# Scores by rows for the maximum and by columns for the probabilities, without transposes

## The chip, the core and the metric

The kernel runs on one core of one Trainium2 chip. The metric is device time in microseconds (us) of one launch. A core has five engines with a queue each: PE (TensorE, matmuls and the transposes that go through it), DVE (VectorE), ACT (ScalarE), POOL (GpSimd) and SP (SyncE), which here issues every DMA. Each engine works through its queue in order and waits on semaphores; a DMA runs beside them once it is issued.

## The reference

One transformer layer over 16 graphs of 512 nodes, model width 384, 8 heads of width 48, inner width 1536, all in float32:

```python
q = split_heads(x @ wq + bq); k = split_heads(x @ wk + bk); v = split_heads(x @ wv + bv)
scores = jnp.einsum('bhqd,bhkd->bhqk', q, k) * scaling
scores = scores + attn_bias[:, None, :, :]
attn = jax.nn.softmax(scores, axis=-1)
ctx = jnp.einsum('bhij,bhjd->bhid', attn, v)
ctx = ctx.transpose(0, 2, 1, 3).reshape(b, n, d)
x = _rmsnorm(x + (ctx @ wo + bo), alpha1, gamma1)
ff = jax.nn.silu(x @ w1 + b1) @ w2 + b2
x = _rmsnorm(x + ff, alpha2, gamma2)
```

The result is `layernorm(x_in + x)`. `attn_bias` is the weighted adjacency `adj`, a matrix of its own for each graph (1 MB); it is not symmetric, since the weights are drawn for each entry.

## The kernel before

**Splitting.** Each float32 operand of a matmul is split in a high part (rounded to PE's format fp32r) and a low part (the rest), and a product is the sum of high x high, high x low and low x high.

**Two phases.** `attention_phase` goes through the 16 batches (graphs) and writes the unnormalised context to DRAM, `feed_forward_phase` goes through them again. Each engine's order is written out by hand in its own `batch(b)`; batches 1 to 14 (1 to 12 on SP) run in a hardware loop. A function call names the batch, the head `h` and the tile of 128 queries `qt` or keys `kt`.

**Projections.** `project` makes one of three 128-row tiles of q or k (`q0`, `k0`, ... `k2`) in a bank of `ps_g`, with nine matmuls; ACT makes the high half (`project_hi`, L816), DVE the low half (`project_lo`, L1062), in a staging buffer. Heads are 48 wide and cross tiles, so SP then copies the rows of each head from the staging buffer to where the head's operand lies: `stack_projection` (L519), one DMA for each part and piece. The pieces of a tile count on two semaphores, "first" for the first head of the tile and "rest" for the others. Tile 1 holds 16 rows of head 2 (first) and heads 3, 4 and 16 rows of head 5 (rest).

**Scores.** `scores(b, h)` (L1368, L1375) multiplies queries as rows by keys as columns, 512 keys wide, for four query tiles into four banks `ps_s`: one matmul over 128 rows (q high 48, q high 48, q low 32 against k high, k low, k high 32) and one over the 16 rows left. These four short ones run side by side in different row groups, for which POOL copies 16 to 32 rows seven times per head (`copy_tails`, L694 to L704).

**Softmax.** `logits` (DVE, L1090) adds the adjacency, negates and takes the row's minimum as the negative maximum; `exponent` (ACT, L839) is exp with that maximum as the bias of each row. The probabilities have queries on partitions, but the product with v needs keys there: `transpose_probs` (PE, L1383) transposes four 128x128 squares into `ps_t`; `pT_high` (ACT, L846) and `pT_low` (DVE, L1097) copy them out as high and low. `attend` (L1396) multiplies v by them, eight matmuls per head; v has a ones column, so that the sum of the exponentials comes with it. `stage_context` (ACT, L243) and `store_context` (SP, L248) bring the result to DRAM.

**Adjacency.** `adj_first` and `adj_s` are two buffers of 1 MB; the adjacency of the next batch is loaded into both, in halves (L497).

**The seam.** In the last batch POOL splits five of six pieces of w1 (`split_w1`) and adds constants to x; the last piece follows behind the seam. PE does the output projection of batch 0 where the projections of a next batch would stand.

## Time and profile before

| | us |
|---|---|
| median of 3 runs | 1906.2 (1905.65 to 1906.47) |
| profiled execution, span | 1904.6 |
| attention phase, up to the first matmul of the feed-forward phase | 988.5 |
| feed-forward phase | 916 |

| engine | busy over the span | busy in 460 to 520 us |
|---|---|---|
| PE | 1882.6 (99%) | 59.83 of 60 |
| DVE | 1331.1 (70%) | 46.56 |
| ACT | 1144.8 (60%) | 46.88 |
| POOL | 1134.4 (60%) | 31.96 |

The span leaves out what lies around the program, so that the median stands 1.6 us above it. The granted clock of PE is at its full level throughout (mean 0.999). The busy time of PE counts a matmul to its modelled end, so neighbouring ones overlap: from start to start is what a matmul costs in a row of them. SP's queue has no busy time on the page; its timeline shows how long each issue takes.

### The profile page before, as it was taken

The page shows a single profiled execution, that of the slowest core. Times are in us where ns is not written, and L with a number is a line of the kernel's source. Part 1 is how long each engine was busy: PE and PEld are TensorE (multiplying, and loading weights), DVE is VectorE, ACT ScalarE, POOL GpSimd, SP SyncE. Part 2 cuts the span into 40 slices and gives each one's busy share as a digit, 9 for nine tenths or more (in the row PEclk, how much of TensorE's full clock was granted, in tenths as well). Part 3 has the DMA queues.
Part 4 walks back from the last instruction along what each step waited for, and adds up shares of the span by engine and source line. Part 5 has one row for each costly group of instructions (what it writes and reads, how often), then busy time and mean ns, then how long its engine had stood idle before and what let it go on. Part 6 is the DMA issues. An engine that isn't in the chain of part 4 may idle for free. (4 is left out here: it accounts for less than half of the span.)

```text
span 1904.6 us, 39547 instructions
## 1 busy us (share of the span) xinstructions
PE 1882.6 (99%) x10336; PEld 1601.8 (84%) x10336; DVE 1331.1 (70%) x2583; ACT 1144.8 (60%) x2059; POOL 1134.4 (60%) x1735
## 2 busy tenths in 40 slices
PE   7999999999999999999999999999999999999998
PEld 6777787777777777777779999999999999999997
DVE  6777777777777777777887565665565665566644
ACT  5777777777777777877784444433444433444432
POOL 4655544655446554556687766676766667656653
PEclk9999999999999999999999999999999999999999
DMA  5545554455454554565552222211222211222101
GB/s 163 155 132 158 151 148 132 136 152 156 131 150 134 151 158 125 146 176 154 153 157 93 89 88 88 86 51 43 84 88 88 86 45 49 84 88 88 40 19 42
DMA packets 118474, 212.26 MB, mean 111 GB/s; under 512 B 19488, under 2 KB 48672, under 8 KB 116512
## 3 DMA queue, kind: packets, MB, share of 16 engines
q1 hardware_dynamic: 118432, 211.77, 36.9%
q8 instruction: 18, 0.29, 0.1%
q14 instruction: 24, 0.20, 0.0%
HBM read 106.83 MB, written 41.94 MB: 78 GB/s over the span
## 5 line engine op out<-in xcount | busy, mean ns | idle before, releaser
L1097 DVE TENSOR_TENSOR pT_lo<-ps_t,pT_hi 128x512 fp32r<-128x512 f32 x512 | 349.2, 688 | 96.0 <-ACT pT_hi L846 94.6
L846 ACT ACTIVATE pT_hi<-ps_t 128x512 fp32r<-128x512 f32 x512 | 303.5, 596 | 140.5 <-PE ps_t L1383 136.5
L839 ACT ACTIVATE probs<-probs,neg_max 128x512 f32<-128x512 f32 x512 | 357.6, 721 | 33.0 <-DVE neg_max L1090 32.0
L1383 PE MATMUL ps_t<-ident,probs 128*128 128x128 f32 x2048 | 311.1, 276 | 5.7 <-DVE pT_lo L1097 3.6
L1383 PEld LDWEIGHTS ps_t<-ident,probs 128*128 128x128 f32 x2048 | 241.8, 140 | 89.2 <-issue 30.8
L1090 DVE CUSTOM_DVE_ANT_0 probs<-ps_s,adj_s 128x512 f32<-128x512 f32 x424 | 278.9, 684 | 53.2 <-PE ps_s L1375 24.3
L1908 DVE TENSOR_TENSOR h_lo<-hidden,h_hi 128x512 fp32r<-128x512 f32 x192 | 168.4, 879 | 163.8 <-ACT h_hi L1812 163.6
L698 POOL CAST tails<-k_wide 16x512 fp32r<-16x512 f32 x384 | 234.9, 612 | 50.5
L2017 PE MATMUL ps_y<-w_hi,h_hi 128*128 128x384 f32 x768 | 257.9, 336 | 0.0
L2017 PE MATMUL ps_y<-w_hi,h_lo 128*128 128x384 f32 x768 | 256.8, 334 | 0.0
L2017 PE MATMUL ps_y<-w_lo,h_hi 128*128 128x384 f32 x768 | 256.8, 334 | 0.0
L694 POOL CAST k_wide<-k_wide 32x512 fp32r<-32x512 f32 x128 | 78.5, 613 | 289.4 <-DMA k_wide<-weights_hi 271.1
L1973 PE MATMUL ps_h<-in_hi,weights_hi 128*128 128x512 f32 x576 | 225.3, 391 | 0.3 <-PEq L366 0.3
L1973 PE MATMUL ps_h<-in_hi,weights_lo 128*128 128x512 f32 x576 | 224.9, 391 | 0.0
L1973 PE MATMUL ps_h<-in_lo,weights_hi 128*128 128x512 f32 x576 | 224.0, 389 | 0.0
L1396 PE MATMUL ps_g<-pT_hi,v_s 128*112 128x512 f32 x512 | 221.5, 433 | 0.1
L1804 ACT ACTIVATE hidden<-ps_h,b_c 128x512 f32<-128x512 f32 x192 | 131.9, 687 | 135.7 <-PE ps_h L1973 135.4
L1790 ACT ACTIVATE squares<-y 128x384 bf16<-128x384 f32 x64 | 33.6, 525 | 289.0 <-DVE y L1855 289.0
L1396 PE MATMUL ps_g<-pT_lo,v_s 128*112 128x512 f32 x512 | 201.6, 394 | 0.0
L1368 PE MATMUL ps_s<-k_wide,q_wide 128*128 128x512 f32 x512 | 150.2, 414 | 0.8 <-DVE neg_max L1090 0.8
L704 POOL CAST q_tails<-tails 16x128 fp32r<-16x128 f32 x384 | 111.3, 290 | 56.8 <-DMA q_wide<-wo_hi 4.4
L2017 PEld LDWEIGHTS ps_y<-w_lo,h_hi 128*128 128x128 f32 x768 | 144.2, 188 | 0.0
(120 smaller groups left out, 4012.4 us busy)
## 6 DMA issues: line engine op xcount, KB each, us to landing
ctx_dram<-ctx_stage SPq DMA_DIRECT2D x128, 224.0 KB
ctx_raw<-ctx_dram SPq DMA_DIRECT2D x15, 1792.0 KB, 7.4
k_wide<-weights_hi SPq DMA_DIRECT2D x188, 96.0 KB, 2.4
q_wide<-weights_lo SPq DMA_DIRECT2D x188, 96.0 KB, 2.3
adj_first<-in_adj SPq DMA_DIRECT2D x30, 512.0 KB, 6.7
adj_s<-in_adj SPq DMA_DIRECT2D x30, 512.0 KB, 6.5
rows<-in_x SPq DMA_DIRECT2D x16, 768.0 KB, 6.1
z<-in_x SPq DMA_DIRECT2D x16, 768.0 KB, 4.6
```

What stands on the lines that cost most here:

```text
L698: pool.tensor_copy(tail(tails, g)[:, h, :], wide_of["k"][TAIL:DH, h, :]).then_inc(tails_copied, 1)
L839: nc.scalar.activation(probs[:, at, :], probs[:, at, :], ACT.Exp, scale=-1.0, bias=neg_max[:, at:at + 1]).then_inc(exp_done, 1)
L846: nc.scalar.activation(pT_hi[:, h % 2, qt, :, :], ps_t[qt % 2][:, :].rearrange("p (k i) -> p k i", k=TT), ACT.Copy)\
L1090: nc.vector.tensor_tensor_reduce(out=probs[:, at, :], in0=ps_s[qt][:, :], in1=rows, scale=-1.0, scalar=BIG, op0=ALU.add, op1=ALU.min, accu ...
L1097: nc.vector.tensor_tensor(pT_lo[:, h % 2, qt, :, :].rearrange("p k i -> p (k i)"), ps_t[qt % 2][:, :], pT_hi[:, h % 2, qt, :, :].rearrange ...
L1368: nc.tensor.matmul(ps_s[qt][:, :], lhsT=wide_of["q"][:, h, toks], rhs=wide_of["k"][:, h, :], start=True, stop=False)
L1383: last = nc.tensor.transpose(ps_t[qt % 2][:, kt * P:(kt + 1) * P], probs[:, ring(h, qt), kt * P:(kt + 1) * P], ident[:, :])
L1396: last = nc.tensor.matmul(out, lhsT=v_head, rhs=pT[:, :, kt, :], start=(kt == 0 and part == 0), stop=(kt == TT - 1 and part == 1))
L1804: nc.scalar.activation(hidden[:, j % BUFS, :], ps_h[j % BUFS][:, :], ACT.Silu, bias=b1_c[:, j:j + 1]).then_inc(hidden_ready, 1)
L1908: nc.vector.tensor_tensor(h_lo[:, j, :], hidden[:, j % BUFS, :], h_hi[:, j, :].bitcast(FP32), ALU.subtract).then_inc(h_lo_done, 1)
L1973: last = nc.tensor.matmul(out_ps, lhsT=lhsT, rhs=rhs, start=(n == 0), stop=(n == 3 * len(pairs) - 1))
L2017: end = nc.tensor.matmul(ps_y[t % 2][:, 0:D], lhsT=lhsT, rhs=rhs, start=(n == 0), stop=(n == 3 * JT - 1))
```

## The change

**Rows and columns.** Scores are computed twice. `row_scores` makes a coarse product, high x high and low x high, with queries on partitions; DVE adds adj and takes the maximum (`row_maximum`, L970 of the changed kernel) and keeps only that. The query tile takes every fourth token, `q_rows[0:PAIR, h, qt:N:TT]`, so that the four maxima of a partition belong to four neighbouring tokens. SP relays them (`relay_maximum`, L516), 128 partitions of 16 bytes, into row 96 of the head's q operand. `column_scores` then makes the full product with keys on partitions, two matmuls per key tile; row 96 of k is ones, so the negative maximum is added by the matmul itself. DVE adds the transposed adjacency `adjT`, a new input, for two key tiles at once (`add_adj`, L984), ACT takes exp of two tiles (`exponent`) and copies two tiles to the high half (`probs_high`), and POOL makes the low halves, a tile at a time (`probs_low`, L684). `attend` takes these without a transpose.

**What goes.** The transposes, `pT_high`, `pT_low`, the tail copies of POOL, the second copy of adj.

**Stacking.** q is stacked high, low (2 parts), k high, high and low (3 parts), from 56 to 50 DMAs per batch. adj and adjT are loaded in four pieces each. Some uses of the two shared banks change places. Three pieces of w1 instead of one are split behind the seam.

```diff
-STACKS = {"q": [(HIGH, 0, 0, DH), (HIGH, DH, 0, DH), (LOW, 2 * DH, 0, TAIL), (LOW, None, TAIL, DH)],
-          "k": [(HIGH, 0, 0, DH), (LOW, DH, 0, DH)]}
+STACKS = {"q": [("q", HIGH, 0), ("q", LOW, DH)], "k": [("k1", HIGH, 0), ("k1", HIGH, DH), ("k2", LOW, 0)]}
...
+            def relay_maximum(b, h):
+
+                wait_apart(sp, max_done, score_no(b, h, TT - 1), consts_loaded)
+                sp.dma_start(q_rows[MAX_ROW:MAX_ROW + 1, h, :].bitcast(FP32), neg_max[:, h % 4, :])\
+                    .then_inc(max_relayed[h % 2], DMA)
...
+            def probs_low(b, h, *kts):
+                for kt in kts:
+                    wait_apart(pool, p_hi_done, pair_no(b, h, kt // 2), consts_ready)
+
+                    wait_past(pool, pv_ready, H * b + h - 1)
+                    pool.tensor_tensor(p_lo[:, h % 2, kt, :], probs[:, h % 2, kt, :], p_hi[:, h % 2, kt, :].bitcast(FP32),
+                                       ALU.subtract).then_inc(p_lo_done, 1)
...
+                    both = probs[:, h % 2, 2 * pair:2 * pair + 2, :]
+                    wait_apart(act, logits_ready, pair_no(b, h, pair), consts_ready)
+                    nc.scalar.activation(both, both, ACT.Exp).then_inc(exp_done, 1)
...
+                    wait_apart(dve, max_done, score_no(b, h, qt) - 1, consts_loaded)
+                    nc.vector.tensor_tensor_reduce(out=row_logits[:, :], in0=ps_r[qt % 2][:, :],
+                                                   in1=adj_s[:, qt, :], scale=-1.0, scalar=BIG,
+                                                   op0=ALU.add, op1=ALU.min,
+                                                   accum_out=neg_max[:, h % 4, qt:qt + 1]).then_inc(max_done, 1)
...
+                    wait_past(dve, p_lo_done, score_no(b, h, 2 * pair + 1) - 2 * TT)
+                    nc.vector.tensor_tensor(probs[:, h % 2, kts, :], ps_pair[pair][:, :, :], adjT_s[:, kts, :],
+                                            ALU.add).then_inc(logits_ready, 1)
...
-            def scores(b, h):
...
-            def transpose_probs(b, h, qt):
...
+            def row_scores(b, h, *qts):
+                for qt in qts:
+                    if qt == 0:
+                        for t, *_ in pieces_of_head(h):
+                            for kind in "qk":
+                                wait_stacked(pe, kind, t, is_rest(t, h), b)
+
+                    wait_past(pe, max_done, score_no(b, h, qt) - 2)
+                    nc.tensor.matmul(ps_r[qt % 2][:, :], lhsT=q_rows[0:PAIR, h, qt:N:TT],
+                                     rhs=k1_rows[0:PAIR, h, :], start=True, stop=True).then_inc(rows_ready, 1)
+
+            def column_scores(b, h, *kts):
+                for kt in kts:
+                    if kt == 0:
+                        pe.wait_ge(max_relayed[h % 2], DMA * (H // 2 * b + h // 2 + 1))
+
+                    wait_past(pe, logits_ready, pair_no(b, h, kt // 2) - TT // 2)
+                    toks = slice(kt * P, (kt + 1) * P)
+                    nc.tensor.matmul(ps_c[kt], lhsT=k1_rows[0:MAX_ROW + 1, h, toks],
+                                     rhs=q_rows[0:MAX_ROW + 1, h, :], start=True, stop=False)
+                    nc.tensor.matmul(ps_c[kt], lhsT=k2_rows[0:PAIR, h, toks],
+                                     rhs=q_rows[0:PAIR, h, :], start=False, stop=True).then_inc(columns_ready, 1)
```

The order on SP, at the end of the loop over batches. Before, from the load of adjacency to the branch (`ctx_stage` is the staged context, `k_wide` the k operand, `weights_hi` holds the staging buffer of k; `REGISTER_ALU` rows compute a semaphore value):

```order
L171 REGISTER_ALU
L497 DMA adj_s<-in_adj 128x2x512 [waits logits_ready,consts_loaded]
L247 REGISTER_ALU
L248 ISA [waits ctx_staged]
L248 DMA ctx_dram<-ctx_stage 7x16x512
L171 REGISTER_ALU [waits scores_ready,consts_loaded]
L519 DMA k_wide<-weights_hi 16x512 [waits proj_hi,proj_lo,consts_loaded]
L519 DMA k_wide<-weights_hi 16x512
L519 DMA k_wide<-weights_hi 48x512 x4
L519 DMA k_wide<-weights_hi 16x512 x2
L664 REGISTER_ALU
L664 COMPARE_AND_BRANCH
```

And now, the end of the same loop:

```order
L497 ISA [waits logits_ready,consts_loaded]
L497 DMA adjT_s<-in_adjT 128x512
L509 DMA k_rows<-weights_hi 48x512 [waits proj_lo,consts_loaded,proj_hi,column_scores_ready]
L509 DMA k_rows<-weights_hi 48x512 x5
L509 DMA k_rows<-weights_hi 16x512 x3
L160 REGISTER_ALU
L516 DMA q_rows<-neg_max 1x128x4 [waits row_maximum_done,consts_loaded]
L236 REGISTER_ALU
L237 ISA [waits ctx_staged]
L237 DMA ctx_dram<-ctx_stage 7x16x512
L664 REGISTER_ALU
L664 COMPARE_AND_BRANCH
```

The eight k DMAs of tile 1 have become three (first) and nine (rest) DMAs; the nine stand behind four single loads of adjT that wait for the last head, and a relay and a store come behind.

PE's order in the first microseconds of a batch, now, where the first row score of head 3 stands (`ps_r` and `ps_c` are the banks of the row and column scores, `ps_g` with `v_s` is attention times values of head 7 of the batch before):

```order
L1170 MATMUL ps_r<-k_rows,q_rows 128x512 [waits row_maximum_done]
L151 REGISTER_ALU [waits q_stacked1_rest]
L151 REGISTER_ALU [waits k_stacked1_rest]
L1170 MATMUL ps_r<-k_rows,q_rows 128x512 [waits row_maximum_done]
L1180 MATMUL ps_c<-q_rows,k_rows 128x512 [waits logits_ready]
L1182 MATMUL ps_c<-q_rows,k_rows 128x512
L1131 ISA
L1195 ISA [waits ctx_staged]
L1197 MATMUL ps_g<-p_hi,v_s 112x512 [waits p_lo_done]
```

Before, head 3 was first touched by `scores(b, 3)`, behind the value projections and the k2 projection of the batch; now its row scores stand behind k2 and ahead of the values.

## Rows read from the trace of the kernel before

**Rows 1.** Windows, a stretch of the attention loop; columns in the first row.
```profile
core 0: us, PE busy (x) PEld busy (x) DVE busy (x) ACT busy (x) POOL busy (x), PEclk, DMA share, GB/s
...
460.00:520.00 60.00, 59.83 (x347) 47.02 (x346) 46.56 (x106) 46.88 (x82) 31.96 (x62) 1.00 0.49 143
```

**Rows 2.** Line L493 on SP, load of xT, its register step once per loop pass.
```profile
L493 SPq FUSED_REGOPS  x12: 37/37/37, 99.1 to 760.6; - x12
```

**Rows 3.** Timeline of PE (start, us, what), and L1340's weight loads.
```profile
504.10 0.39 PE L1396 MATMUL ps_g<-pT_lo,v_s 128*112 128x512 f32 x1
504.33 0.60 PE L1383 MATMUL ps_t<-ident,probs 128*128 128x128 f32 x4
504.68 0.47 PE L1396 MATMUL ps_g<-pT_hi,v_s 128*112 128x512 f32 x1
...
505.22 0.40 PE L1396 MATMUL ps_g<-pT_hi,v_s 128*112 128x512 f32 x1
505.46 0.40 PE L1396 MATMUL ps_g<-pT_lo,v_s 128*112 128x512 f32 x1
...
510.59 0.33 PE L1340 MATMUL ps_g<-weights_lo,in_hi 128*128 128x384 f32 x1
510.76 0.34 PE L1340 MATMUL ps_g<-weights_hi,in_lo 128*128 128x384 f32 x1
...
L1340 PEld LDWEIGHTS ps_g<-in_hi,weights_hi x288: 186/188/334, 5.5 to 946.1; 128*128 128x128 f32 x144
```

**Rows 4.** Timeline of SP in the loop: start, us that the issues take, what.
```profile
496.87 1.86 SPq L519 DMA_DIRECT2D q_wide<-weights_lo  x3
498.77 0.59 SPq L519 DMA_DIRECT2D tails<-weights_lo  x1
...
502.61 1.13 SPq L497 DMA_DIRECT2D adj_s<-in_adj  x2
503.99 0.88 SPq L248 DMA_DIRECT2D ctx_dram<-ctx_stage  x1
505.10 5.35 SPq L519 DMA_DIRECT2D k_wide<-weights_hi  x8
```

**Rows 5.** Waits of SP, 460 to 580 us (two batches): total, times, longest.
```profile
SPq L248 <- ACT ctx_stage L243: 12.3, 4, 3.5
SPq L514 <- DVE weights_hi L1062: 7.0, 2, 3.6
```

**Rows 6.** DMA issues, 450 to 700 us: KB each, median us from issue to landing.
```profile
k_wide<-weights_hi SPq DMA_DIRECT2D x48, 96.0 KB, 2.4
...
k_wide<-weights_hi SPq DMA_DIRECT2D x17, 32.0 KB, 2.8
```

**Rows 7.** Timeline of DVE, in the loop and in the feed-forward phase.
```profile
501.49 0.69 DVE L1090 CUSTOM_DVE_ANT_0 probs<-ps_s,adj_first 128x512 f32<-128x512 f32 x1
502.10 0.08 DVE L1090 DVE_READ_ACCUMULATOR2_ANT neg_max<- 128x1 f32 x1
502.10 0.69 DVE L1097 TENSOR_TENSOR pT_lo<-ps_t,pT_hi 128x512 fp32r<-128x512 f32 x1
...
1322.44 0.65 DVE L1885 SCALAR_TENSOR_TENSOR y<-y,rms,alpha_b 128x384 f32<-128x384 f32 x1 [3.26 <-POOL rms L1723]
1323.19 0.56 DVE L1890 TENSOR_TENSOR z<-y,z 128x384 f32<-128x384 f32 x1
```

**Rows 8.** Timeline of ACT in the loop.
```profile
506.03 0.72 ACT L839 ACTIVATE probs<-probs,neg_max 128x512 f32<-128x512 f32 x1
506.64 0.60 ACT L846 ACTIVATE pT_hi<-ps_t 128x512 fp32r<-128x512 f32 x1
```

**Rows 9.** Timeline of POOL in the last two batches.
```profile
920.37 3.78 POOL L267 TENSOR_TENSOR ctx_raw<-ctx_raw 128x512 f32<-128x512 f32 x3
...
964.18 0.83 POOL L290 CAST weights_hi<-adj_first 128x768 fp32r<-128x768 f32 x1
965.08 1.85 POOL L292 TENSOR_TENSOR weights_lo<-adj_first,weights_hi 128x768 fp32r<-128x768 f32 x1
...
975.88 1.02 POOL L329 TENSOR_TENSOR rows<-rows,gamma_b 128x384 f32<-128x384 f32 x1
```

**Rows 10.** Timeline of the first microseconds, SP's first stack DMAs.
```profile
13.32 1.25 SPq L519 DMA_DIRECT2D k_wide<-weights_hi  x2
```

**Rows 11.** Timeline of PE, the first matmul of the feed-forward phase.
```profile
988.46 0.47 PE L1973 MATMUL ps_h<-in_hi,weights_hi 128*128 128x512 f32 x1 [0.33 <-PEq L366]
```

More of the change, by code:

```diff
@@ L72, in stacks_of @@
     for h in heads_of_tile(t):
-        for part, row, first, past in STACKS[kind]:
-            for tile, src, dim, n in pieces_of_head(h, first, past):
-                if tile == t:
-                    out.append((h, part, None if row is None else row + dim - first, src, n))
-    return out
-def tail_heads(t):
-    return [h for h in range(H) if pieces_of_head(h, TAIL, DH)[0][0] == t]
+        for tile, src, dim, n in pieces_of_head(h):
+            if tile == t:
+                out.extend((h, name, part, row + dim, src, n) for name, part, row in STACKS[kind])
+    return out
 FIRST_COLS, REST_COLS, ALL_COLS = slice(0, P), slice(P, D), slice(0, D)
@@ L667, in _ @@
             batch(LAST - 1)
-            batch(LAST, last=True)
+            last_batch()
         @block.gpsimd
@@ new lines, in next_input @@
+                def next_input(k):
+                    if not last:
+                        xT_high(b + 1, k)
+                        return
+                    if k == 0:
+                        act.wait_ge(shared.consts_loaded, 5 * DMA)
+                        act.wait_ge(proj_ready, 2 * KT * B)
+                        act.wait_ge(v_ready, TT * B)
+                    shared.context_high(act, xT_hi, 0, k)
+                if not first:
+                    stage_context(b - 1, 6)
+                exponent(b, 0, 0)
@@ L898, in batch @@
-                pT_high(b, 2, 0)
-                exponent(b, 2, 2)
-                exponent(b, 2, 3)
-                if not first:
-                    high("k2")
-                pT_high(b, 2, 1)
-                if first:
-                    xT_high(1, 0)
-                    xT_high(1, 1)
-                else:
-                    stage_context(b, 0)
-                if last:
-                    context(0)
-                pT_high(b, 2, 2)
-                if first:
-                    xT_high(1, 2)
+                probs_high(b, 1, 1)
@@ new lines, in low, with context_low, scale @@
+                    if last_but_one and step in WO_STEPS:
+                        shared.invert_sums(dve, 0, WO_STEPS.index(step))
+                def context_low(k):
+                    if last:
+                        shared.context_low(dve, xT_hi, xT_lo, 0, k)
+                def scale(t):
+                    if last:
+                        shared.first_scale(dve, 0, t)
+                row_maximum(b, 2, 0)
+                low("q2")
+                row_maximum(b, 2, 1, 2)
+                add_adj(b, 0, 0)
@@ new lines, in attend @@
+            def attend(b, h, *kts):
+                out = ps_g[value_bank(b, h)][0:V_COLS, :]
+                for kt in kts:
+                    if kt == 0:
+                        if h == H - 1:
+                            wait_for_bank("pv7", b + 1)
+                        elif not (h == H - 2 and isinstance(b, int) and b == LAST):
+                            wait_for_bank(f"pv{h}", b)
+                    if h == 0:
+                        pe.wait_ge(v_lo_done, TT * b + kt + 1)
+                    pe.wait_ge(p_lo_done, score_no(b, h, kt))
+                    for part, p in enumerate((p_hi, p_lo)):
+                        last = nc.tensor.matmul(out, lhsT=v_s[:, kt, h, :], rhs=p[:, h % 2, kt, :],
@@ new lines, in batch @@
+                row_scores(b, 2, 0)
+                column_scores(b, 0, 0, 1)
+                row_scores(b, 2, 1, 2)
+                column_scores(b, 0, 2)
+                projection("k2")
+                row_scores(b, 2, 3)
+                row_scores(b, 3, 0)
+                column_scores(b, 0, 3)
+                if not first:
+                    attend(b - 1, 7, 0)
+                row_scores(b, 3, 1)
+                if not first:
+                    attend(b - 1, 7, 1)
+                row_scores(b, 3, 2)
@@ L1524, in batch @@
[L1524 to L1534 removed]
+                row_scores(b, 4, 0, 1)
+                column_scores(b, 2, 0, 1)
@@ L1541, in _ @@
+                if not last:
+                    row_scores(b + 1, 1, 3)
+                attend(b, 6, 3)
             prologue_project("k0")
```

1050 lines of the change are left out of this document (414 added, 636 removed).

## Prediction

> **What bounds the kernel now.** I read the windows of the attention phase first, then the instruction timelines of PE, SP, DVE, ACT and POOL, then SP's waits and the DMA landings. In a stretch of 60 us PE is busy for 59.83, DVE for 46.56, ACT for 46.88 and POOL for 31.96 [rows 1]; a batch lasts (760.6 - 99.1) / 11 = 60.14 us [rows 2]. So the attention phase is PE's: whatever leaves PE's queue is time, as long as nothing else fills up. What can fill up has to be looked for, and the queue that no busy share shows is SP, which issues every transfer. On it a stack DMA of rows takes 1.90 / 3 = 0.635 us, a context store 1.11 us with its wait, a load of adjacency 0.69 us [rows 4]. Before, a batch had 56 stack DMAs, 8 stores and 5 loads: 35.6 + 8.9 + 3.5, some 48 us of 60, and SP stood waiting for (12.3 + 7.0) / 2 = 9.7 us per batch [rows 5], which closes the sum. SP had about a sixth of its time spare.
>
> **The change on PE.** A 512-column matmul advances PE by 0.23 us, one of 384 columns by 0.17 to 0.18, four transposes by 0.35 and a little more for the matmul behind them [rows 3]. What stays per batch: 64 matmuls of attention times values and 54 of the q and k projections (118 x 0.23 = 27.1) and 36 of the value projection (6.3), 33.4 together. The rest of the 60.0, 26.6 us, is transposes and old scores. In their place stand 32 row scores and 64 column score matmuls, 96 x 0.23 = 22.1. PE's work is 55.5 us per batch, 4.6 less. Over 15 batches that would be 69 us, if PE stayed full.
>
> **DVE, ACT and POOL stay under that.** DVE: an operation on 128x512 from PSUM starts every 0.61 us [rows 7]. The row maxima write one tile, so 16 of the 32 stand right behind another and wait for its end; the nearest row is the add that starts 0.10 us behind the end of the operation it needs, 1322.44 + 0.65 to 1323.19 [rows 7], which makes 0.79 here. 16 x 0.61 + 16 x 0.79 = 22.4; 16 additions over 1024 columns at no more than 1.22, 19.5; the low halves of projections and values 6.7: 48.6 us. ACT: an exponential of 512 takes 0.61 to the next start, the copies less [rows 8], so 16 double exponentials and 16 double copies cost at most 16 x 1.22 + 16 x 1.2 = 39 us, stagings and high halves 11: 50 at worst, below 46 likely. POOL: the low halves go from DVE to POOL, at 3.78 / 3 = 1.26 us each [rows 9]; 32 of them and 3 of x are 44.1 us. The tail copies that go away are nothing in themselves, they were hidden. The wider bodies of DVE and ACT therefore gain nothing by themselves: their time was cover before and is cover now.
>
> **SP.** Per batch now: 50 stack DMAs x 0.635 = 31.8, 8 stores 8.9, 9 loads 6.2 (four pieces of adj and four of adjT where four larger ones stood), some 0.15 for the wait at the head of each group, 1.5, and 8 relays of the maxima. No row shows a relay. The nearest are a stack DMA with its wait, 0.81, below it a load, 0.69, above it a store, 1.11 (all of them take it from SBUF or DRAM to one queue); I take 0.81, since both sides are SBUF: 6.5. Sum 54.9 of 55.5 us. A queue in order that also has to wait at fixed points cannot be filled that far, so I look for the longest loop through it.
>
> **The loop that sets the batch.** PE's first row score of head 3 waits for the k rows of tile 1, part "rest", and these nine DMAs are the last group of the SP loop, behind the adjT loads. Walked around:
> 1. From that row score PE goes to the second row score of head 6, which stands behind projection q0: 14 row scores, 26 column matmuls, 26 of attention times values and 9 of q0, 75 x 0.23 = 17.25, and the four value tiles 6.3: 23.55 us.
> 2. DVE takes that tile's maximum (0.61, before it the matmul's end and a semaphore, 0.5) and then the low half of q0, 0.75: 1.9 us. POOL's low halves of head 1 come about 0.5 us later than PE wants them, since ACT holds their high copy back behind the high halves of the values: 0.5.
> 3. From the first DMA of q0 on SP finds every condition met and only issues: q0 6, k0 3 + 6, q1 8, k1 3 + 9, 35 x 0.635 = 22.2; group heads 0.9; 4 stores 4.4; 3 relays 2.4; 8 loads 5.5: 35.4 us, 34.8 to the start of its last DMA.
> 4. That one lands 2.4 us after its start (the larger pieces' median; the 32 KB ones show 2.8) [rows 6]; PE starts.
>
> Sum 23.55 + 1.9 + 0.5 + 34.8 + 2.4 = 63.1, taken as 63. PE then stands about 5 us in front of head 3 in each batch, and some 1 to 2 us in front of the first column scores, whose relay is issued late by the same queue; these lie inside the 7.5 us that PE has too much. So the batch goes from 60.14 to 63 us. Ends: relays at 0.69, landing at 2.0, no lateness of POOL give 61.8, loads at the 0.6 of a smaller transfer 61.2; relays at 1.11, landing at 2.8 and 1 us of waiting in part 1 give 65.3.
>
> **The ends of the phase.** The first stack DMA starts at 13.32 [rows 10]. Up to the k1 rows of batch 0 SP issues 35 stack DMAs, 4 loads and 2 relays, 26.6 us, and they land at 42.3. POOL's clearing of the k2 rows and DVE's ones row lie in front of that, beside loads. The first loop lacks values and the last head of a batch before, but POOL's chain of 12 low halves (15 us) sets some 19 us for part 1, and six loads of constants stand in SP's part, 3.6: 59.8. Thus head 3 of batch 1 starts at 102, of batch 15 at 102 + 14 x 63 = 984, and 3 more since POOL divides the context in batch 14 (six of 1.26), mostly inside the slack: 987. In the last batch POOL is the bound: 30 low halves 37.8, three pieces of w1 at 0.83 + 1.85 and gaps, 8.7 [rows 9], the four powers 4.2 and four gammas 4.4, and about 6 us before it gets going and while PE projects values: 61. The feed-forward phase starts at 1048, where it started at 988.46 [rows 11]; three pieces of w1 more behind the seam (8.7 us) are covered by its first six column blocks, 12.4 us of PE. It is unchanged otherwise, so the span is 1904.6 + 59.5 = 1964, and with the 1.6 by which the median stands above the profiled execution **1965 us**.
>
> **A rule that speaks against it.** The row scores take every fourth token of q as their weights, a step of four floats. A weight load of 128 columns takes 188 ns now and hides under the 0.23 us of a matmul [rows 3]. The Trainium skill (Advanced Engine Details and Errata, SBUF Cachelines) says that a read wants two hits on a 16-byte line and that a new line for every element has a penalty; by that rule the load would show.
>
> **Rivals.** (a) The weight loads of the row scores double, to 0.38 us (2 x 188 ns), and show: 0.15 x 14 = 2.1 us in the loop, 14 times: 1995. Nothing in the trace has such a step; for no cost stands that a load already takes 188 / 128 = 1.5 ns per column, slow enough to fetch a line for each: 10%. The Trainium skill's rule above is this case. (b) The other side: SP is not the bound, PE stays full. That needs part 3 and 4 together under 55.5 - 26.0 = 29.5 us instead of 37.2, so stack DMAs at 0.42; below 34.1 the change stops being a loss. Then head 3 of batch 15 starts near 878, the phase ends at 939, the kernel takes 1856. Against it stands that the stack DMAs go out at one and the same step in [rows 4], whether three rows of operands or one; for it only that I may count a wait as closed that is open earlier, or that the queue issues faster where it never waits: 14%. (c) The waits I see as closing the loop overlap better and SP counts only by its sum, 54.9 and some 3 us of waits, 58 us per batch: 102 - 2 + 812 + 3 + 61 = 976, 1893. 13%, spread over 1875 to 1925. (d) The relay lands late because it writes 128 pieces of 16 bytes: 1 to 2 us per batch in front of a column score in part 1, 1980 to 1993; it is inside my main case.
>
> **How the numbers follow.** Main case, 1935 to 1993: 63%. Rival (a) to 2015: 10%. (b) 14%, (c) 13%. Range 1885 to 2003: it leaves out (b), some 3% of (c) and 3% at the end of (a). A change under 0.2% could not be told from none; faster 0.20, within 0.03, slower 0.77.
>
> **What would show it.** In the profile after: PE idle of about 5 us once per batch before a row score, released by a DMA of k rows; PE busy near 55 of 63; SP issuing without a gap from the q0 stack to the end of the k1 stack; loop period from SP's load of xT near 63. If the period is near 55.5 and PE is full, part 3 is wrong; if PE waits for the relay or for POOL rather than for k rows, part 1 is. If row-score matmuls step by over 0.3 us, the stride counts.

## The result: slower, and by more than predicted

| | before | after |
|---|---|---|
| median | 1906.25 us | 2034.97 us (2033.32 to 2038.21, 4 runs) |
| profiled span, granted clock | 1904.6 us, 0.999 | 2031.5 us, 0.969 |
| first feed-forward matmul | 988.46 us | 1105.40 us |
| from there to the end | 916.1 us | 926.1 us |

The ratio is 1.0679, 95% interval 1.0664 to 1.0694. The forecast was 1965, range 1885 to 2003: right in sign, 70 us short, and outside the range. The same landmark as in the prediction, the first row score of head 3, starts at 45.3 in batch 0, at 108.0 in batch 1, 957.7 in batch 14 and 1029.6 in batch 15. Set against the forecast's own terms:

| stretch | forecast | measured | share of the 70 |
|---|---|---|---|
| start to head 3 of batch 0 | 42.3 | 45.3 | 3 |
| batch 0 | 59.8 | 62.8 | 3 |
| batches 1 to 13, each | 63 | 65.36 | 31 |
| batch 14 | 66 | 72.0 | 6 |
| head 3 of batch 15 to the seam | 61 | 75.8 | 15 |
| feed-forward phase | 916.1 | 926.1 | 10 |
| median over profiled execution | 1.6 | 3.5 | 2 |

First the windows, which answer to [rows 1]: one of the loop and two of the last batch (the columns are those of [rows 1]).

```profile
462.00:522.00 60.00, 54.91 (x232) 44.29 (x230) 41.75 (x83) 40.41 (x50) 39.39 (x32) 0.97 0.51 141
```
```profile
1080.00:1090.00 10.00, 6.23 (x16) 2.53 (x14) 3.85 (x3) 6.77 (x9) 9.83 (x10) 0.71 0.50 164
1090.00:1100.00 10.00, 3.85 (x14) 2.87 (x14) 2.35 (x3) 2.42 (x4) 8.30 (x9) 0.50 0.01 2
```

Every engine has gone down except POOL. No compute engine is full in the loop, and the clock is no longer 1.00. The period on SP, for [rows 2]: (827.4 - 108.1) / 11 = 65.39 us.

```profile
L486 SPq FUSED_REGOPS  x12: 42/43/48, 108.1 to 827.4; - x12
```

PE's timeline at the landmark of batch 5, which answers to [rows 3]:

```profile
435.63 0.81 PE L1170 MATMUL ps_r<-k_rows,q_rows 96*128 96x512 f32 x1 [3.46 <-DMA k_rows<-weights_hi]
436.24 0.63 PE L1180 MATMUL ps_c<-q_rows,k_rows 97*128 97x512 f32 x1
436.67 0.63 PE L1182 MATMUL ps_c<-q_rows,k_rows 96*128 96x512 f32 x1
437.09 0.63 PE L1197 MATMUL ps_g<-p_hi,v_s 128*112 128x512 f32 x1
...
438.80 0.51 PE L1197 MATMUL ps_g<-p_lo,v_s 128*112 128x512 f32 x1
439.14 0.39 PE L1170 MATMUL ps_r<-k_rows,q_rows 96*128 96x512 f32 x1
439.37 0.40 PE L1197 MATMUL ps_g<-p_hi,v_s 128*112 128x512 f32 x1
```

This is the wait that was forecast, at its place, released by the k rows: 3.5 us. And behind it is what was not: the next matmul starts 0.61 us later, those behind it 0.43 us apart, and only from 439.14 on is the step 0.23 again. From 435.63 the eighth successor starts at 439.14, 3.5 us later instead of 8 x 0.23 = 1.8. The engine stood still, and behind that the granted clock is at the lower of its two levels, 1.2 GHz; a few us later it is back at 2.4 GHz (windows just behind the wait and after it):

```profile
436.00:439.00 3.00, 3.00 (x8) 2.22 (x8) 0.99 (x3) 0.22 (x1) 1.05 (x1) 0.50 0.64 153
440.00:443.00 3.00, 3.00 (x16) 2.63 (x15) 2.97 (x5) 1.54 (x2) 0.00 (x0) 1.00 0.26 78
```

The Trainium skill (TensorE: Matmul & The Clock Gate, What's actually happening) has a gate with two levels that is set by how busy PE has been. The granted 0.50 and 1.00, and the steps of 0.43 and 0.23 us, agree.

SP from the q0 stack to the landing of the last k rows, the same batch (compare [rows 4]):

```profile
463.70 3.75 SPq L509 DMA_DIRECT2D q_rows<-weights_lo  x6
467.71 1.95 SPq L237 DMA_DIRECT2D ctx_dram<-ctx_stage  x2
469.85 0.55 SPq L516 DMA_DIRECT2D q_rows<-neg_max  x1
470.64 1.87 SPq L509 DMA_DIRECT2D k_rows<-weights_hi  x3
472.84 1.01 SPq L491 DMA_DIRECT2D adj_s<-in_adj  x2
474.03 3.68 SPq L509 DMA_DIRECT2D k_rows<-weights_hi  x6
...
488.97 0.98 SPq L497 DMA_DIRECT2D adjT_s<-in_adjT  x2
490.20 0.88 SPq L237 DMA_DIRECT2D ctx_dram<-ctx_stage  x1
491.40 0.96 SPq L497 DMA_DIRECT2D adjT_s<-in_adjT  x2
492.55 6.08 SPq L509 DMA_DIRECT2D k_rows<-weights_hi  x9
498.80 0.52 SPq L516 DMA_DIRECT2D q_rows<-neg_max  x1
```

SP issues without a stop worth the name: 463.70 to the last start at about 498.0 is 34.3 us, forecast 34.8. PE's next landmark is at 500.48. From its start to the next issue a relay costs SP 0.81 us and a store 1.12 (medians of 200 to 900 us), both as taken; a load costs 0.585, where 0.69 was taken, and that is the missing half microsecond. The landing, for [rows 6], is 3.0 us for a 96 KB piece against 2.4 before:

```profile
k_rows<-weights_hi SPq DMA_DIRECT2D x282, 96.0 KB, 3.0
```

Waits of PE between 200 and 900 us, eleven batches (total, times, longest):

```profile
PE ps_r L1170 <- DMA k_rows<-weights_hi: 41.5, 22, 3.6
...
PE ps_g L1197 <- POOL p_lo L684: 3.9, 10, 0.4
PE ps_c L1180 <- DMA q_rows<-neg_max: 3.8, 10, 0.6
```

The forecast's loop can thus be measured part by part. Means over batches 3 to 12, from PE's and SP's timelines, of the kernel after and of those runs below that bear on the loop ("landing" is the time from the start of the last k DMA to the first row score of head 3; "wait" is the step to that row score; "eight" is the time from it to its eighth successor, 1.8 if all step by 0.23):

| | head 3 to q0 stack | SP, q0 to last k | landing | batch | wait | eight |
|---|---|---|---|---|---|---|
| forecast | 25.95 | 34.8 | 2.4 | 63.1 | 5 | 1.8 |
| after | 28.3 | 34.2 | 2.7 | 65.4 | 3.9 | 3.2 |
| e1_awake | 26.6 | 34.2 | 2.9 | 63.6 | 1.2 | 2.1 |
| e3_contiguous | 28.2 | 34.2 | 2.9 | 65.5 | 4.2 | 3.1 |
| e4_no_low_k | 27.9 | 30.0 | 3.5 | 61.3 | 2.1 | 2.7 |
| e6_act_stores | 28.8 | 33.2 | 4.2 | 66.1 | 5.5 | 3.5 |
| e8_pairs | 29.1 | 32.7 | 3.0 | 64.5 | 3.9 | 3.5 |
| e9_pool_loads | 26.7 | 33.1 | 4.1 | 64.4 | 0.6 | 2.1 |
| e11_adj_early | 26.7 | 30.6 | 4.0 | 61.4 | 1.5 | 2.1 |
| e14_best_no_low_k | 26.7 | 28.4 | 5.7 | 60.7 | 0.2 | 2.0 |

Batch is the mean from head 3 of batch 1 to that of batch 14, so it can differ from the sum of its row by up to 0.6. Two things in the last rows are not what their column says. In e14 the k rows land 4.0 us after the start of their last DMA, and PE comes for them 1.7 us later. And in e9, e11 and e14 SP no longer only issues in its part: it stands there for a condition for about 3.5, 1.0 and 3.7 us per batch; in the other rows it never does.

### The profile page after: what moved, and what is told of

It is laid out like the page before. It is cut to its first block and busy times, and to the rows that moved or that the text cites. A ratio compares the mean times of both kernels' runs of the same rounds, so it can differ in the third digit from the quotient of the medians.

```text
span 2031.5 us, 33805 instructions
## 1 busy us (share of the span) xinstructions
PE 1898.2 (93%) x8800; PEld 1633.2 (80%) x8800; DVE 1334.6 (66%) x2328; ACT 1086.9 (54%) x1589; POOL 1336.2 (66%) x1310
## 5 line engine op out<-in xcount | busy, mean ns | idle before, releaser
L684 POOL TENSOR_TENSOR p_lo<-probs,p_hi 128x512 fp32r<-128x512 f32 x512 | 650.8, 1296 | 332.1 <-ACT p_hi L833 327.7
L970 DVE CUSTOM_DVE_ANT_0 row_logits<-ps_r,adj_s 128x512 f32<-128x512 f32 x512 | 351.6, 687 | 209.2 <-PE ps_r L1170 184.0
L984 DVE TENSOR_TENSOR probs<-ps_c,adjT_s 128x1024 f32<-128x1024 f32 x256 | 312.3, 1220 | 56.4 <-PE ps_c L1182 31.2
L825 ACT ACTIVATE probs<-probs 128x1024 f32<-128x1024 f32 x256 | 269.8, 1054 | 125.0 <-DVE probs L984 123.2
L1170 PE MATMUL ps_r<-k_rows,q_rows 96*128 96x512 f32 x512 | 224.9, 450 | 69.9 <-DMA k_rows<-weights_hi 54.5
L833 ACT ACTIVATE p_hi<-probs 128x1024 fp32r<-128x1024 f32 x256 | 267.9, 1053 | 3.8
L1197 PE MATMUL ps_g<-p_hi,v_s 128*112 128x512 f32 x512 | 219.0, 428 | 30.3 <-POOL p_lo L684 20.6
L1180 PE MATMUL ps_c<-q_rows,k_rows 97*128 97x512 f32 x512 | 209.4, 409 | 5.1 <-DMA q_rows<-neg_max 5.0
L1197 PE MATMUL ps_g<-p_lo,v_s 128*112 128x512 f32 x512 | 213.5, 417 | 0.0
L1182 PE MATMUL ps_c<-q_rows,k_rows 96*128 96x512 f32 x512 | 208.3, 407 | 0.0
L232 ACT ACTIVATE ctx_stage<-ps_g 112x512 f32<-112x512 f32 x128 | 76.3, 596 | 149.1 <-PE ps_g L1197 88.3
```

Source lines behind the costliest of these rows:

```text
L684: pool.tensor_tensor(p_lo[:, h % 2, kt, :], probs[:, h % 2, kt, :], p_hi[:, h % 2, kt, :].bitcast(FP32), ALU.subtract).then_inc(p_lo_done, 1)
L825: nc.scalar.activation(both, both, ACT.Exp).then_inc(exp_done, 1)
L833: nc.scalar.activation(p_hi[:, h % 2, kts, :], probs[:, h % 2, kts, :], ACT.Copy)\
L970: nc.vector.tensor_tensor_reduce(out=row_logits[:, :], in0=ps_r[qt % 2][:, :], in1=adj_s[:, qt, :], scale=-1.0, scalar=BIG, op0=ALU.add, o ...
L984: nc.vector.tensor_tensor(probs[:, h % 2, kts, :], ps_pair[pair][:, :, :], adjT_s[:, kts, :], ALU.add).then_inc(logits_ready, 1)
L1170: nc.tensor.matmul(ps_r[qt % 2][:, :], lhsT=q_rows[0:PAIR, h, qt:N:TT], rhs=k1_rows[0:PAIR, h, :], start=True, stop=True).then_inc(rows_re ...
```

## The experiments

Theory A: the loop through PE, SP and the k rows is right, and what it missed is the clock behind its own wait. The rivals are named with each run. Every kernel starts from the changed one, with before timed beside it on the same chip; the diffs are shortened.

| run | median us | ratio to before | interval (95%) |
|---|---|---|---|
| e1_awake | 2011.44 | 1.055 | 1.0532 to 1.0567 |
| e2_k1_first | 2049.58 | 1.0747 | 1.0729 to 1.0765 |
| e3_contiguous | 2033.45 | 1.0662 | 1.0644 to 1.068 |
| e4_no_low_k | 1971.23 | 1.0331 | 1.0314 to 1.0348 |
| e5_k1_early | 2027.21 | 1.0625 | 1.0607 to 1.0642 |
| e6_act_stores | 2040.06 | 1.0697 | 1.0679 to 1.0715 |
| e7_seam | 2032.06 | 1.0662 | 1.0644 to 1.068 |
| e8_pairs | 2022.47 | 1.0612 | 1.0594 to 1.0629 |
| e9_pool_loads | 2018.72 | 1.0581 | 1.0564 to 1.0599 |
| e10_pool_awake | 2039.63 | 1.0699 | 1.0681 to 1.0717 |
| e11_adj_early | 1985.58 | 1.042 | 1.0403 to 1.0438 |
| e12_last_low | 2030.16 | 1.0644 | 1.0626 to 1.0662 |
| e13_best | 1973.21 | 1.0351 | 1.0334 to 1.0368 |
| e14_best_no_low_k | 1956.20 | 1.026 | 1.0243 to 1.0277 |

### Keep PE at work in the wait (e1_awake)

```diff
+                    if h == 3 and qt == 0:
+                        wait_past(pe, max_done, score_no(b, h, qt) - 2)
+                        for _ in range(12):
+                            nc.tensor.matmul(ps_r[qt % 2][:, :], lhsT=q_rows[0:PAIR, 2, 0:P],
+                                             rhs=k1_rows[0:PAIR, 2, :], start=True, stop=True)
```

> Ahead of the first row score of head 3 PE now runs 12 extra matmuls into the same bank (12 x 0.23 = 2.8 us), in the 3.5 us in which it waited for the k rows; the result does not change. Theory A (the loop through SP and the k rows is right, and what was left out of it is the clock: in the changed kernel the first 8 matmuls behind that wait step by 0.42 to 0.61 us in place of 0.23, 3.5 us for 1.8, with some 0.2 us more behind them): the eight take about 1.9 us, the batch falls from 65.4 to 63.7, the kernel by 14 x 1.7 = 24 us, from 2035 to 2011. Rival (the time is another engine's and PE only shows it late): the steps get short, but the period stays at 65.4 and the time at 2035; if PE was less idle than it looks, it rises by up to 14 x 2.8 = 39 us.

Measured 2011.44, 23.5 us less than the changed kernel, from 12 matmuls more per batch. The same landmark, in PE's timeline of this run:

```profile
682.00 0.62 PE L1175 MATMUL ps_r<-k_rows,q_rows 96*128 96x512 f32 x1 [0.89 <-DMA k_rows<-weights_hi]
682.46 0.39 PE L1185 MATMUL ps_c<-q_rows,k_rows 97*128 97x512 f32 x1
682.69 0.40 PE L1187 MATMUL ps_c<-q_rows,k_rows 96*128 96x512 f32 x1
682.92 0.40 PE L1202 MATMUL ps_g<-p_hi,v_s 128*112 128x512 f32 x1
```

PE is idle for 0.9 us, not 3.5, and from the second step on the matmuls behind are 0.23 us apart. The granted clock there is 1.00:

```profile
682.00:685.00 3.00, 3.00 (x12) 2.50 (x13) 1.77 (x5) 0.67 (x1) 1.25 (x2) 1.00 0.52 129
```

Part 1 of the loop fell from 28.3 to 26.6; SP's part stayed at 34.2. This settles the largest missing term.

### The k rows ahead of the adjT loads (e2_k1_first, e5_k1_early)

```diff
                 relay_maximum(b + 1, 0)
+                stack_projection(b + 1, "k", 1, (1,))
                 load_adjT(b + 1, 0)
                 load_adjT(b + 1, 1)
                 shared.store_context(sp, ctx_dram, b, 4)
                 load_adjT(b + 1, 2)
                 load_adjT(b + 1, 3)
-                stack_projection(b + 1, "k", 1, (1,))
```

> The nine DMAs of the k rows of tile 1 stand ahead of the four loads of adjT and one store on SP, no longer behind them. In the changed kernel these five go from 488.97 to 492.55. Theory A: the k rows land 3.6 us earlier, PE's wait of 3.5 us in front of head 3 goes, the clock drop of 1.7 us with it; batch 65.4 to 60.5 or 61, kernel 2035 to between 1965 and 1980, if the late adjT (needed by the first addition of the next batch) does not take the wait over; then 62 to 63 and 2000. Rival (POOL's low halves or the value projections hold the batch): period 65, time within 0.5% of 2035.

Slower, by 14.6 us. The wait for the k rows went (0.2 us), as expected, but the store of head 4 now stood behind nine DMAs. ACT waited for it with the next staging, and PE for ACT (timelines of ACT and of PE, one place):

```profile
575.58 0.60 ACT L232 ACTIVATE ctx_stage<-ps_g 112x512 f32<-112x512 f32 x1 [7.11 <-DMA ctx_dram<-ctx_stage]
```
```profile
576.31 0.76 PE L1197 MATMUL ps_g<-p_hi,v_s 128*112 128x512 f32 x1 [4.41 <-ACT ctx_stage L232]
576.87 0.63 PE L1197 MATMUL ps_g<-p_lo,v_s 128*112 128x512 f32 x1
```

A wait of 4.8 us took the place of one of 3.9, with the low clock behind it. My expectation had looked only at adjT. In e5 the store keeps its place ahead of the stack, and only the adjT loads move.

> As the run with the k rows of tile 1 first, but the context store of head 4 stays ahead of them; only the four loads of adjT (2.4 us with what lies between) go behind. That run was slower: PE's wait in front of head 3 shrank to 0.2 us as expected, and a new one of 4.8 us stood in front of attention times values of head 7, because the late store kept ACT's staging buffer, and the clock fell behind it for 16 matmuls. Theory A: without that wait the batch is 65.4 - 2.4 - 0.5 (less clock drop) = 62.5, kernel about 1993. Rival (the adjT loads are as needed where they are): DVE waits for adjT up to 2.6 us and the batch stays at 64.5 to 65.5, 2025 to 2035.

2027.2: the rival, that the loads are as urgent as the rows. DVE waits for adjT, 42.0 us in eleven batches, and a row score 3.1 us behind it:

```profile
DVE probs L984 <- DMA adjT_s<-in_adjT: 42.0, 11, 3.9
```

So neither of the two other orders gives back more than 7.8 us: each moves the wait to whatever now stands late in SP's queue. That points to the queue's length as the bound, with the k rows only the place where it came out, which is more than the forecast's loop said; the runs with fewer DMAs below test it.

### Contiguous weights (e3_contiguous)

```diff
-lhsT=q_rows[0:PAIR, h, qt:N:TT],
+lhsT=q_rows[0:PAIR, h, qt * P:(qt + 1) * P],
```

> The row scores take 128 neighbouring tokens as weights, in place of every fourth. This leaves out the right assignment of the maxima to the queries, nothing else; all work is the same. The weight load of a row score falls from 309 ns to the 190 ns of the others. Rival (a) of the prediction: 309 ns against a step of 0.23 us show, 0.08 us for each of 32, of them 14 to 20 on the loop: period down by 1.1 to 1.6 us, the kernel by 16 to 25 us. Theory A: the load lies under the matmul ahead of it, since a row score that follows another kind of matmul steps by 0.23 us in the trace, only the pairs of row scores take 0.05 us more: period down by 0.1 to 0.3 us, time by 2 to 5 us.

The weight loads of the row scores, of the changed kernel and of this run (min/median/max ns):

```profile
L1170 PEld LDWEIGHTS ps_r<-k_rows,q_rows x512: 307/309/338, 18.5 to 1070.8; 96*128 96x128 f32 x171
```
```profile
L1170 PEld LDWEIGHTS ps_r<-k_rows,q_rows x512: 186/188/334, 18.2 to 1071.3; 96*128 96x128 f32 x171
```

The load falls by 0.12 us, the time by 1.5 us, within the two runs' spread, and the batch does not move. A strided load costs two thirds more and hides. The Trainium skill (Advanced Engine Details and Errata, SBUF Cachelines) has a penalty for a new line on every access. The 309 against 188 ns agree with it. It does not reach PE's step: the median from a row score to a column score is 0.235 us in both kernels, and that from one row score to the next, 0.288 strided and 0.285 contiguous, is not longer because of the stride.

### Fewer DMAs: ten stacks (e4_no_low_k), four loads (e8_pairs)

```diff
-"k": [("k1", HIGH, 0), ("k1", HIGH, DH), ("k2", LOW, 0)]}
+"k": [("k1", HIGH, 0), ("k1", HIGH, DH)]}
```

> The low rows of k are not stacked (that operand stays zero, so the term low k x high q is left out of the scores, while all matmuls still run): 40 stack DMAs per batch in place of 50, 14 in place of 21 k stacks between the q0 stack and the end of the k1 stack. Theory A: 7 x 0.62 = 4.3 us less in that part, batch 65.4 to about 61, or below 60 if the wait and so the drop of the clock go too; kernel 1955 to 1975. Rival (PE or POOL holds the batch): period 65, time unchanged.

1971.2, and SP's part fell by 4.2 us, as worked out. 63.7 us for ten DMAs per batch less, with all of PE's, DVE's and ACT's work in place: SP bounds the changed kernel.

```diff
-                sp.dma_start(adjT_s[:, t, :], adjT[b, t * P:(t + 1) * P, :]).then_inc(adjT_loaded[t], DMA)
+                sp.dma_start(adjT_s[:, t:t + 2, :],
+                             adjT[b, t * P:(t + 2) * P, :].rearrange("(t p) k -> p t k", p=P)).then_inc(adjT_loaded[t], DMA)
```

and adj alike.

> adj and adjT are loaded two tiles at a time, 4 loads per batch in place of 8 (a load costs SP 0.5 us with what lies between, so 4 x 0.5 = 2.0 us less in part 3 of the loop). Theory A: batch 65.4 to 63.3, kernel about 2004. Rival (a load of twice the size holds SP twice as long, or the later wait for the second tile of a pair gives the gain back): batch 65 to 65.4, 2028 to 2035.

A pair holds SP no longer than a single tile did (for two singles, see 1.01 us at 472.84 above):

```profile
595.45 0.36 SPq L493 DMA_DIRECT2D adj_s<-in_adj  x1
596.00 3.68 SPq L514 DMA_DIRECT2D k_rows<-weights_hi  x6
599.99 0.34 SPq L493 DMA_DIRECT2D adj_s<-in_adj  x1
```

SP's part fell by 1.5 us, but part 1 grew by 0.8: in PE's timeline 12 to 14 steps of 0.43 stand behind the wait, where the changed kernel mostly has 7 to 9. Two fifths of the expected gain, 12.5 of 31 us, arrived. What sets the number of slow steps was not tried.

### Another engine's queue (e6_act_stores, e9, e10, e11)

```diff
                 shared.stage_context(act, ps_g[value_bank(b, h)], h)
+                if not (isinstance(b, int) and b == LAST and h >= H - 2):
+                    shared.store_context(act, ctx_dram, b, h)
```

and the stores of that phase are taken out of SP's order.

> The eight context stores of a batch are issued by ACT, each right behind its staging, no longer by SP. In the loop through the k rows stand four of them (about 0.95 us each on SP). Theory A: part 3 shortens by 3.8 us, PE's wait for the k rows nearly goes and the clock drop of 1.7 us with it; ACT takes 8 x 0.9 = 7.2 us more, 51 of 60. Batch 60 to 61, kernel 1955 to 1970. Rival (ACT becomes late: every staging blocks it for a DMA issue and a wait for its own end, 1.2 us each, in front of exponentials that PE wants): batch 63 to 66, kernel 2000 to 2045.

2040.1, nothing gained. Two timelines at one place, the eight DMAs of q1 on SP and the store on ACT:

```profile
612.53 5.82 SPq L509 DMA_DIRECT2D q_rows<-weights_lo  x8
```
```profile
614.01 0.79 ACTq L237 DMA_DIRECT2D ctx_dram<-ctx_stage  x1
```

In the changed kernel those eight take 4.97 us. Not the one that SP is issuing while ACT issues gets longer, but one or two that start 1 to 2 us after ACT's; here

```profile
615.91 1.17 SPq L509 DMA_DIRECT2D q_rows<-weights_lo  x1
```

in place of 0.59 us. So a DMA issued by ACT is mostly paid on SP as well. The four stores had cost SP's part 4.4 us, 3.5 of issuing and the gaps; its other issues grew by 3.3 us in sum (q rows 1.5, k rows 0.9, loads 0.9), so that 1.0 us came off, and the last rows landed in 4.2 us. What in the chip delays these issues no run shows. The rival had the number right, but not for its reason, which was ACT being late. The Trainium skill (DMA: Bandwidth & Descriptors, Issuing engines are not separate DMA queues) allows such a move to save the issuing engine's time only. Here it saved about a quarter of that.

e9 keeps the pairs and lets POOL issue them:

```diff
+                load_adj(b + 1, 0)
+                probs_low(b, 5, 0, 1)
+                load_adj(b + 1, 2)
+                probs_low(b, 5, 2, 3)
...
+                probs_low(b, 6, 0)
+                load_adjT(b + 1, 0)
+                probs_low(b, 6, 1, 2, 3)
+                load_adjT(b + 1, 2)
```

> adj and adjT are loaded in pairs as in the run with pairs, and POOL issues these four loads, each between two low halves at a place where its condition is already met in the trace, so SP issues none of them; the sums of batch 14 are inverted at q0 and k0 as in the run on the seam. Theory A: the part of the loop that SP issues falls from 32.7 us (run with pairs) to 30.6, since four loads of 0.5 us go; 28.3 + 30.6 + 2.9 = 61.8 us a batch, 64.5 to 61.8, kernel 2022 - 14 x 2.7 - 3 = 1982. Rival (POOL's issues hold up its low halves, or its transfers slow the row stacks as ACT's did, when four stores on ACT took only 1.0 of 3.8 us off that part and the k rows landed in 4.2 in place of 2.7 us): batch 64 to 66, kernel 2015 to 2040.

2018.7: the numbers of the rival. PE's wait for the k rows had gone, and a new one had come:

```profile
DVE row_logits L991 <- DMA adj_s<-in_adj: 44.7, 11, 4.2
```

DVE stands 4.1 us per batch for the second pair of adj, which POOL issues at 608.88, two low halves behind the point where it could. SP, too, now waits: of its part of 33.1 us it stands some 3.5 for the low half of a k projection, which DVE makes late: SP's issues of 610.52 and 614.92 have 3.5 us between them. Without that its part would be 29.6 us, where 30.6 was expected.

> The run with POOL's loads, and 10 extra matmuls (2.3 us) ahead of the first row score of head 3, as in the run that kept PE at work. Theory A: the wait there is about 2.3 us without them, the clock drop behind it 1.0 to 1.7 us; batch 61.8 to about 60.5, kernel 1960 to 1970. Rival: as for the run with POOL's loads, less 24 us where the wait for the k rows is still over 3 us.

2039.6, 21 us more than e9. With a wait of only 0.6 us to fill, ten matmuls more are work: PE's row score now starts 2 us after the k rows have landed. The cure of e1 helps only where the wait is.

```diff
                 load_adj(b + 1, 0)
+                load_adj(b + 1, 2)
-                probs_low(b, 5, 0, 1)
-                load_adj(b + 1, 2)
-                probs_low(b, 5, 2, 3)
+                probs_low(b, 5, 0, 1, 2, 3)
```

> As the run with POOL's loads, but POOL issues both pairs of adj ahead of the low halves of head 5, no longer the second pair two low halves later. In the run before, PE's wait for the k rows was gone (0.55 us) and the first eight steps behind it took 2.05 us, but DVE stood 4.1 us per batch for that adj, and the next row scores with it; the batch stayed at 64.4. Theory A (SP's queue was the bound; what came in its place was this one load, issued at 608.9 where its condition was met at about 604): the wait goes, batch 60.5 to 61.5, kernel 1965 to 1980. Rival (the whole order of the batch is set by more than SP, any gain turns into the next wait): 63.5 to 64.5, 2005 to 2020.

1985.6, batch 61.4: SP's part is now 30.6, 3.6 less than in the changed kernel, and the steps behind the wait are nearly all at 0.23. The landing is slower, 4.0 us. One place in POOL's order was worth 33 us. It has a price at the end: in batch 14 both loads stand behind POOL's six operations on the context, DVE waits 10.5 us for adj, and that batch takes 70.9 us. e13 and e14 keep this stall; no run moved it.

### The ends (e7_seam, e12_last_low)

In batch 14 of the changed kernel PE stands for 7.8 us from 1004.23. POOL's timeline there:

```profile
997.76 3.78 POOL L256 TENSOR_TENSOR ctx_raw<-ctx_raw 128x512 f32<-128x512 f32 x3
1007.00 3.71 POOL L261 TENSOR_TENSOR ctx_raw<-ctx_raw,inv_sum 128x512 f32<-128x512 f32 x3 [5.45 <-DVE inv_sum L251]
1010.66 4.97 POOL L684 TENSOR_TENSOR p_lo<-probs,p_hi 128x512 fp32r<-128x512 f32 x4
```

```diff
-                        shared.invert_sums(dve, 0, WO_STEPS.index(step))
+                        for part in {"q0": (0, 1), "k0": (2, 3)}.get(step, ()):
+                            shared.invert_sums(dve, 0, part)
```

and `split_w1(0)`, `split_w1(2)`, `split_w1(4)` of the last batch go from POOL's list to DVE's.

> Only batches 14 and 15. In batch 14 DVE inverts the four pieces of the sums at q0 and k0, no longer one at each projection, so that POOL's division of the context does not stand for the fourth (5.5 us there, a stall of PE of 7.8). In the last batch the three pieces of w1 are split by DVE, not POOL (8.1 us of POOL's queue). Theory A: batch 14 goes from 72.0 to 66 or 67 us; the stretch from head 3 of the last batch to the first feed-forward matmul, where POOL's queue is the bound, from 75.8 to 67 to 69; together 11 to 14 us, kernel 2021 to 2024. Rival (ends are set by the k rows and the seam's own waits): under 4 us.

2032.1, 2.9 us less. Batch 14 went from 72.0 to 68.6: POOL no longer waits for the sums, but its six operations, 7.5 us, still stand ahead of the low halves of head 5, and PE still stands for 3.5. The last stretch did not move, 76.5: in its first half POOL had been waiting, and DVE, with the pieces of w1, is now busy for 9.8 of 10 us. That contradicts the forecast, in which POOL bounds the whole stretch.

```diff
+                if last:
+                    probs_low(6, 0, 1)
                 scale(2)
...
+                if last:
+                    probs_low(7, 0, 1, 2, 3)
```

(on DVE; POOL's calls for heads 6 and 7 go).

> Only the last batch: the eight low halves of heads 6 and 7 are made by DVE, which is busy for 1.6 of 10 us there, in place of POOL (8 x 1.26 = 10.1 us less on POOL behind head 5). The prediction had POOL as the bound of the whole last batch; the run in which DVE split the three pieces of w1 left that stretch at 76.5 us. Theory B: only its second half, from about 1076 on, is POOL's (POOL busy for 9.8 of 10 us there, PE at 1.2 GHz): the stretch falls from 75.8 to 67 to 69 us, kernel 2027 to 2030. Rival: the chain through the four norms (power on POOL, scale on DVE, gamma on POOL) is the bound by itself: 74 to 76 us.

The last stretch fell from 75.8 to 70.0 us, a little less than expected and far from the rival's 74 to 76. Its second half is POOL's.

### Everything together (e13_best, e14_best_no_low_k)

> The runs with adj early on POOL and with the last low halves on DVE together; they touch different stretches. Theory: 61.4 us a batch and 70 us for the last stretch as in the two alone, so 1985.6 - 5 = 1980. Rival (the last stretch depends on how late the batches ahead of it are): 1984 to 1988. In either case no faster than the kernel before (1907).

1973.2, 12 us under e11 in the median, of which the last stretch, 76.3 to 70.0, accounts for 6. The rest is not explained: the executions of each kernel spread over 8 us, the two profiled ones differ by 1.7 us (1980.1 and 1978.4), and the loop not at all (61.4, 61.5). With its full computation this is the fastest version found, 3.0% faster than the changed kernel and 3.5% slower than the one before.

> The kernel of the other run without the stacking of the low rows of k (low k x high q is left out of the scores, all matmuls still run): 7 stack DMAs less in part 3, 10 less per batch. Theory A, loop closed by SP: 26.6 + (30.6 - 4.3) + 3.5 = 56.4, which is where PE's own work (55.5) closes the loop too: 57 to 58 a batch, kernel 1980 - 14 x 4 = 1925. Rival (something other than SP holds the batch at 61, for example the relay and DVE's maxima): 60 to 61.4, kernel 1970 to 1980. If PE's work of 55.5 were reached in full, 1895.

1956.2, and the batch 60.7, the rival's number: it is not SP alone. (The median is below the rival's 1970 since the base came out at 1973.) The windows of the changed kernel and of this one, 400 to 700 us:

```profile
400.00:700.00 300.00, 274.13 (x1135) 220.33 (x1134) 208.93 (x411) 198.77 (x241) 203.31 (x161) 0.97 0.50 136
```
```profile
400.00:700.00 300.00, 291.59 (x1241) 237.78 (x1241) 226.67 (x444) 215.33 (x263) 230.40 (x193) 0.99 0.46 129
```

PE waits for the k rows no more, and is busy for 97%. Its 250 matmuls at the median steps, 214 x 0.233 + 36 x 0.175, are 56.2 us (the forecast had 55.5). Of the other 4.5 the largest part, 1.7, lies in front of row scores behind DVE's maxima, and 1.1 in front of attention times values. DVE's maxima wait for adj, 2.5 us per batch:

```profile
DVE row_logits L983 <- DMA adj_s<-in_adj: 28.0, 20, 2.5
```

adj has one buffer: it can be loaded only when head 7's last maximum is taken, and head 0 of the next batch wants it at once. That this is the next bound was read from the waits, not tried. SP stands idle for 3.7 us in its part of the loop, so it is no longer the bound there.

## Why the prediction was wrong, step by step

- **What bounds the kernel now, and that SP takes over: right.** PE gave up its fullness, and ten DMAs less gave 64 us back (e4).
- **Part 1 of the loop, "75 x 0.23": the step that failed.** It took 26.2 us on PE instead of 23.55 (28.3 instead of 25.95 with DVE's and POOL's share). The forecast put 5 us of standing in front of head 3 and then let the next matmul step as if PE had never stopped. Behind that wait eight of them step by 0.43: 1.4 to 1.7 us a batch, 24 us in all, shown by e1. Of the rest, the 0.5 us from the late low halves was foreseen in another term, the steps are 0.233 us, not 0.23 (75 of them 0.25 us more), and a few tenths were not followed up. So the mechanism of the loop, PE, SP, the k rows, was right, and this term of its sum was too small because the matmuls behind the wait were priced at the full clock.
- **Part 3, SP's 34.8 us: right**, 34.2; the relay cost the 0.81 that was taken, though no row had shown one, and a load 0.585, not 0.69. **Part 4**: landing 2.7, not 2.4.
- **Together** the loop was sized at 63 and is 65.4, just above the upper end given, 65.3. Those ends had the clock in none of their terms, so the range did not either.
- **Batch 14, "3 more": failed.** It is 6.6 more. The six operations were counted, the wait between them was not: the fourth inversion stands in DVE's order behind the k1 projection, and POOL stood 5.5 us for it. Of this, 3.4 us came back in e7.
- **The last stretch, POOL's 61 us: failed as a bound for all of it.** POOL's low halves, powers and gammas are about as long as taken (a low half 1.34 instead of 1.26 us). But POOL waits 7.2 us for ACT and 4.0 for a piece of w1 (6 were allowed), and behind its last operation, 1098.46, come another 7 us that the sum did not have: PE's values of head 7 and the copies of x1, with PE at 1.2 GHz. Lightening the first half of POOL's list gave nothing (e7), the second 5.8 us (e12).
- **The feed-forward phase, "covered": failed**, 10 us. PE did not wait for w1, but POOL split the three pieces ahead of the context's division, and PE waits for that:

```profile
1110.62 1.29 POOL L279 CAST weights_hi<-w_raw 128x768 fp32r<-128x768 f32 x1
1111.99 2.18 POOL L281 TENSOR_TENSOR weights_lo<-w_raw,weights_hi 128x768 fp32r<-128x768 f32 x1
1114.12 5.77 POOL L256 TENSOR_TENSOR ctx_raw<-ctx_raw 128x512 f32<-128x512 f32 x3
```
```profile
1133.55 0.69 PE L327 MATMUL ps_x<-wo_hi,ctx_hi 128*128 128x384 f32 x1 [7.46 <-DVE ctx_lo L273]
```

  Before, the division came first, at 988.45, and PE did not stop. No run took this apart. The 7.5 us and the matmuls behind them, which step by 0.32 us where 384 columns otherwise take 0.175, account for most of the 10.
- **The first 6 us**, up to head 3 of batch 1, were not followed up.
- **Rivals.** (a) The weight loads grew, to 0.31 and not 0.38 us, and hid: e3. (b) and (c): SP is the bound, and the waits did close the loop. What the forecast missed about (b): even in e14, where SP stands idle for 3.7 us in its part, the batch stays at 60.7, above the 60.1 of before. That suggests that the change would not have won with a free SP either; no run shows it. (d) The relay is waited for 0.4 us at a time, not 1 to 2.

## What to carry to other kernels

Whoever forecasts a wait of several microseconds in front of PE has to ask for the low clock behind it as well, here 1.4 to 1.7 us for each wait of 3.9: put both into the sum, and look for them at the ends too. A queue that issues everything is a resource with a length. Count the DMAs per batch; moving them within it moves the wait and does not shorten it, and larger DMAs do. When a cover is claimed ("the split is hidden"), ask what else stands in the same engine's order behind it.
